# Expert tiles started from the counts of five chunks, with the last rows sent between the tiles

## The diff under test

The list of tiles is made three times instead of once (`tiles_listed`): twelve tiles that are full by the counts of chunks 0 to 4, eight more by the counts of chunks 0 to 6, and the rest by all. The sends count in a semaphore for each of the three stages, and the load of a stage's first tile waits for that stage's sends. The sends of chunks 6 and 7 are eight groups of four, put into Pool's loop ahead of tiles 0, 1, 3, 5, 7, 9, 11 and 13. Until tile 14 VectorE makes the low half that Pool made before. The list for the first stage stands in VectorE's queue after the work of chunk 5, the second after chunk 7, the third inside tile 2. TensorE waits for the last index, the last `m4_ln` and the last `rows5_high` ahead of the tiles. Loads are no longer in loops, some buffers lie elsewhere, the counting constants are set a few instructions later, and the norm of chunk seven of layer three moves in the queues of TensorE, ScalarE and VectorE to the end of its step. The hunks with renamed buffers and with that move on ScalarE and TensorE are left out.

```diff
+STAGES = [(0, 5, 0, 12), (5, 7, 12, 20), (7, NCH, 20, 40)]
+LATE = [(c, k, q) for c in (6, 7) for k in range(2) for q in range(2)]
+LATE_AT = (0, 1, 3, 5, 7, 9, 11, 13)
+POOL_FROM = 14
...
+        def stage_of(c):
+            return [g for g, (c0, c1, _, _) in enumerate(STAGES) if c0 <= c < c1][0]
...
+        def pool_low(t, k):
+            return k == 1 and t >= POOL_FROM
 
         def low_made(t, k):
-            if k in POOL_LOW:
-                return S("low5_pool"), t * len(POOL_LOW) + POOL_LOW.index(k) + 1
-            return S("low5"), t * len(DVE_LOW) + DVE_LOW.index(k) + 1
+            made = [(u, j) for u in range(t + 1) for j in range(NHB if u < t else k + 1)]
+            by_pool = sum(pool_low(u, j) for u, j in made)
+            if pool_low(t, k):
+                return S("low5_pool"), by_pool
+            return S("low5"), len(made) - by_pool
...
+            def load5(t, s):
+                g = [i for i, (_, _, t0, _) in enumerate(STAGES) if t0 == t]
+                if g:
+                    chunks = STAGES[g[0]][1] - STAGES[g[0]][0]
+                    for k in range(2):
+                        for q in range(2):
+                            sp.wait_ge(*when(f"sent_{k}_{q}_{g[0]}", 16 * 4 * chunks))
+                    sp.wait_ge(*when("tiles5", g[0] + 1))
+                    if g[0] == len(STAGES) - 1:
+                        sp.wait_ge(*when("slots_empty", 16 * (E + 1)))
+                if t >= 2:
+                    sp.wait_ge(*when("turned5", t - 1))
+                    sp.wait_ge(*when("ids5", t - 1))
+                row = sp.value_load(rows5t[0:1, t:t + 1], min_val=0, max_val=E * CAP + (EMPTY - 1) * SLOTS)
+                sp.dma_start(XS[s], slots_d[bass.ds(row, SLOTS), :].rearrange("(p i) v -> p i v", i=SUB)) \
+                    .then_inc(S(f"loaded_xs_{s}"), 16)
+
+            for t in range(2):
+                load5(t, t)
             sp.wait_ge(*when("pads5", 1))
             for e in range(E):
                 row = sp.value_load(pads5[0:1, e:e + 1], min_val=e * CAP, max_val=e * CAP + 2 * COLS)
                 sp.dma_start(slots_d[bass.ds(row, SLOTS), :].rearrange("(p i) v -> p (i v)", i=SUB),
                              empty[:, e, :]).then_inc(S("slots_empty"), 16)
-            sp.wait_ge(*when("slots_empty", 16 * (E + 1)))
-            for k in range(2):
-                for q in range(2):
-                    sp.wait_ge(*when(f"sent_{k}_{q}", 16 * 4 * NCH))
-            sp.wait_ge(*when("tiles5", 1))
-
-            def load5(t, s):
-                if later(t, 2):
-                    sp.wait_ge(*when("turned5", t - 1))
-                    sp.wait_ge(*when("ids5", t - 1))
-                row = sp.value_load(rows5t[0:1, bass.ds(t, 1)], min_val=0, max_val=E * CAP + (EMPTY - 1) * SLOTS)
-                sp.dma_start(XS[s], slots_d[bass.ds(row, SLOTS), :].rearrange("(p i) v -> p i v", i=SUB)) \
-                    .then_inc(S(f"loaded_xs_{s}"), 16)
-
-            for t in range(2):
-                load5(t, t)
-            for b in range(1, NT // ROUND):
-                for r in range(2):
-                    load5(b * 2 + r, r)
-            load5(NT - 1, 0)
+            for t in range(2, NT):
+                load5(t, t % 2)
...
             def send5(c, k, q):
-
+                g = stage_of(c)
                 if k == 1:
                     ns = slice(8 * c + 4 * q, 8 * c + 4 * q + 4)
-                    pool.wait_ge(*when(f"sent_0_{q}", 16 * 4 * (c + 1)))
+                    pool.wait_ge(*when(f"sent_0_{q}_{g}", 16 * 4 * (c - STAGES[g][0] + 1)))
                     nc.gpsimd.tensor_copy(dest5[:, ns], later5[:, ns]).then_inc(S("dest5_later"), 1)
                     pool.wait_ge(*when("dest5_later", 2 * c + q + 1))
                 for n in range(8 * c + 4 * q, 8 * c + 4 * q + 4):
                     pool.indirect_dma_start(
                         slots_d, bass.IndirectOffsetOnAxis(ap=index[:, k, n:n + 1], axis=0),
-                        rows5[:, n * RW:(n + 1) * RW], None).then_inc(S(f"sent_{k}_{q}"), 16)
+                        rows5[:, n * RW:(n + 1) * RW], None).then_inc(S(f"sent_{k}_{q}_{g}"), 16)
 
             pool.wait_ge(*when("dest5", 2))
-            for c in range(NCH):
+            for c in range(LATE[0][0]):
...
-                if t < NT:
-                    low5_pool(t, POOL_LOW[0])
+                if t in LATE_AT:
+                    c, k, q = LATE[LATE_AT.index(t)]
+                    pool.wait_ge(*chunk("rows5_low", c))
+                    pool.wait_ge(*chunk("index5_1", c))
+                    send5(c, k, q)
+                if t < NT and pool_low(t, 1):
+                    low5_pool(t, 1)
...
             l3_vector(1)
-            nc.vector.tensor_copy(before16, mat("before")).then_inc(S("counting"), 1)
-            nc.vector.memset(ones16, 1.0).then_inc(S("counting"), 1)
-            for i in range(2):
-                nc.vector.memset(VR[i][:, :, 128:129], 1.0).then_inc(S("counting"), 1)
-            link(nc.vector.tensor_copy(base5[0], vec("cap0", E)))
-            link(nc.vector.tensor_scalar(dest5f, mats[:, M["iota"], 0:64], vec("row0"), None, ALU.add))
-            nc.vector.tensor_scalar(later5, dest5f, float(2 * P * TILES), None, ALU.add).then_inc(S("dest5"), 1)
-            nc.vector.tensor_copy(max5, base5[0]).then_inc(S("dest5"), 1)
-
...
+            def tiles_listed(g):
+
+                chunks, (t0, t1), last = STAGES[g][1], STAGES[g][2:], g == len(STAGES) - 1
+                before, after = done5[g % 2], done5[(g + 1) % 2]
+                link(nc.vector.tensor_tensor(full5, base5[chunks % 2][0:1, :], vec("cap0", E)[0:1, :], ALU.subtract))
+                link(nc.vector.tensor_scalar(full5, full5, 1.0 / SLOTS,
+                                             ((SLOTS - 1) / SLOTS if last else 0.0) - 0.5 + 0.5 / SLOTS,
+                                             ALU.mult, ALU.add))
+                link(nc.vector.tensor_scalar(full5, full5, 2.0 ** 23, None, ALU.add))
+                link(nc.vector.tensor_scalar(full5, full5, -2.0 ** 23, None, ALU.add))
+                link(nc.vector.tensor_tensor(full5, full5, before[:, 0:E], ALU.subtract))
+                src, dst = full5, cum5a
+                for d in (1, 2, 4):
+                    link(nc.vector.tensor_copy(dst[:, 0:d], src[:, 0:d]))
+                    link(nc.vector.tensor_tensor(dst[:, d:], src[:, d:], src[:, 0:E - d], ALU.add))
+                    src, dst = dst, (cum5b if dst is cum5a else cum5a)
+                if not last:
+                    link(nc.vector.tensor_scalar(src, src, float(t1 - t0), None, ALU.min))
+                link(nc.vector.tensor_tensor(after[:, 0:E], before[:, 0:E], src, ALU.add))
+                link(nc.vector.tensor_tensor(after[:, 1:E], after[:, 1:E], src[:, 0:E - 1], ALU.subtract))
+                link(nc.vector.tensor_tensor(delta5, before[:, 1:E + 1], after[:, 0:E], ALU.subtract))
+                link(nc.vector.tensor_scalar(delta5, delta5, float(SLOTS), float(CAP), ALU.mult, ALU.add))
+                n = t1 - t0
+                cmp5, sum5t = (route[0:1, 160 * i:160 * i + n * E].rearrange("p (t e) -> p t e", e=E) for i in range(2))
+                tiles, at = mats[0:1, M["iota"], 0:n], slice(t0, t1)
+                link(nc.vector.tensor_tensor(cmp5, tiles.unsqueeze(2).broadcast_to([1, n, E]),
+                                             src.unsqueeze(1).broadcast_to([1, n, E]), ALU.is_ge))
+                link(nc.vector.tensor_reduce(exp5[:, at], cmp5, AX, ALU.add))
+                link(nc.vector.tensor_tensor(sum5t, cmp5, delta5.unsqueeze(1).broadcast_to([1, n, E]), ALU.mult))
+                link(nc.vector.tensor_reduce(rows5f[:, at], sum5t, AX, ALU.add))
+                link(nc.vector.tensor_scalar(sum5t[:, :, 0], tiles, before[:, 0:1], float(SLOTS), ALU.add, ALU.mult))
+                link(nc.vector.tensor_tensor(rows5f[:, at], rows5f[:, at], sum5t[:, :, 0], ALU.add))
+                nc.vector.tensor_copy(rows5t[:, at], rows5f[:, at]).then_inc(S("tiles5"), 1)
+                link(nc.vector.tensor_scalar(exp5[:, at], exp5[:, at], float(E - 1), None, ALU.min))
+                digits = exp5.rearrange("p (b r) -> p b r", r=ROUND)
+                bs = slice(t0 // ROUND, t1 // ROUND)
+                link(nc.vector.scalar_tensor_tensor(pack5[:, bs], digits[:, bs, 1], float(E), digits[:, bs, 0],
+                                                    ALU.mult, ALU.add))
+                link(nc.vector.tensor_scalar(pack5[:, bs], pack5[:, bs], float(E), None, ALU.mult))
+                if t0:
+                    link(nc.vector.tensor_tensor(pack5[:, bs], pack5[:, bs], digits[:, t0 // ROUND - 1:t1 // ROUND - 1, 1],
+                                                 ALU.add))
+                else:
+                    link(nc.vector.tensor_tensor(pack5[:, 1:t1 // ROUND], pack5[:, 1:t1 // ROUND],
+                                                 digits[:, 0:t1 // ROUND - 1, 1], ALU.add))
```

(99 more changed lines are left out.)

## The computation

```python
t = t + _L2_ffn_ref(_ln_t(t), ...)
t = t + _L3_attn_ref(_ln_t(t), ...)      # linear attention
t = t + _L3_ffn_ref(_ln_t(t), ...)       # the experts
...
logits = flat @ router_w.T
probs = jax.nn.softmax(logits, axis=-1)
topk_probs, topk_idx = jax.lax.top_k(probs, TOP_K)          # TOP_K = 2
...
h1 = jnp.einsum('nc,ehc->neh', flat, w1)                    # 64 -> 682
h3 = jnp.einsum('nc,ehc->neh', flat, w3)
h = jax.nn.silu(h1) * h3
y = jnp.einsum('neh,ech->nec', h, w2)                       # 682 -> 64
out = jnp.einsum('ne,nec->nc', gates, y)
```

## The kernel as it stood

| | us |
|---|---|
| median of three runs | 1106.0 |
| the profiled execution's own time | 1105.0 |
| its span | 1103.1 |
| TensorE busy | 903.9 (82%) |
| VectorE busy | 827.7 (75%) |
| Pool busy | 691.1 (63%) |
| row sends (L748), 128 | 127.6, 0.997 each |
| first and last row send begin at | 577.5 and 745.8 |
| result sends (L771), 156 | 190.4, 1.22 each |
| Pool's low halves (L783), 39 | 45.0, 1.15 each |
| VectorE's low halves (L1425), 156 | 107.9, 0.69 each |

### Its profile

How to read it: one execution, slowest core, us unless ns; L and a number is a source line. 1 busy time by engine, 2 the same in 40 slices (tenths; PEclk the granted TensorE clock), 3 DMA queues, 4 the chain that set the end, 5 groups by cost and what they waited for, 6 DMA issues and landing times.

```text
span 1103.1 us, 21208 instructions
## 1 busy us (share of the span) xinstructions
PE 903.9 (82%) x6566; PEld 513.8 (47%) x6566; DVE 827.7 (75%) x1700; ACT 692.1 (63%) x1286; POOL 691.1 (63%) x753
## 2 busy tenths in 40 slices
PE   4969999987999997788888876007999999999970
PEld 3445555543445763443445543003555555655540
DVE  7876666758875856788478886305999999999985
ACT  1855555545446655656576653006999999999975
POOL 2955555542778654377107777772888888887880
PEclk9989999998999999799899996557999999999995
DMA  5000000010002210001100000200111111111106
GB/s 224 0 3 1 2 1 1 1 44 29 1 1 90 78 42 0 1 2 44 48 1 26 26 25 26 65 25 27 32 37 34 37 33 33 37 33 37 32 24 232
DMA packets 25664, 39.59 MB, mean 36 GB/s; under 512 B 6420, under 2 KB 14488, under 8 KB 25304
## 3 DMA queue, kind: packets, MB, share of 16 engines
q1 hardware_dynamic: 16472, 28.86, 8.1%
q0 software_dynamic: 9088, 9.39, 2.8%
HBM read 24.76 MB, written 13.47 MB: 35 GB/s over the span
## 4 chain that ended last, share of the span: by engine, by line
PE 61%; DVE 14%; POOL 11%; issue 6%; ACT 5%; DMA 1%; SPq 0%; POOLq 0%; ACTq 0%; DVEq 0%
PE bank L2373 16%; PE bank L2349 9%; POOL slots L748 7%; PE bank L1839 6%; PE bank L1850 3%; PE bank L1916 2%; PE bank L1841 2%; PE bank L1864 2%; POOL stage L730 1%; DVE T L852 1%; PE bank L1933 1%; PE bank L2086 1%; PE bank L1867 1%; PE bank L2111 1%; PE bank L1958 1%
## 5 line engine op out<-in xcount | busy, mean ns | idle before, releaser
L2373 PE MATMUL bank<-stage,big 128*128 128x512 f16 (+1 forms) x858 | 225.6, 382 | 7.1 <-issue 4.0
L771 POOL DMA_INDIRECT results<-stage,small x156 | 190.4, 1221 | 43.3 <-issue 33.5
L748 POOL DMA_INDIRECT slots<-T,index x128 | 127.6, 997 | 86.4 <-DVE index L1311 48.4
L1410 DVE TENSOR_TENSOR T<-bank,T 128x512 f32<-128x512 f32 x195 | 134.0, 687 | 62.3 <-ACT T L1757 57.3
L1757 ACT ACTIVATE T<-bank 128x512 f32<-128x512 f32 x234 | 139.4, 596 | 26.4 <-PE bank L2373 19.9
L1739 ACT ACTIVATE stage<-T 128x512 f16<-128x512 f32 x234 | 146.3, 625 | 1.3 <-DVE T L1412 0.4
L2349 PEld LDWEIGHTS bank<-l2w,stage 128*128 128x128 f16 (+1 forms) x1716 | 109.0, 98 | 73.5 <-issue 38.8
L2349 PE MATMUL bank<-l2w,stage 128*128 (+1 forms) x1716 | 134.6, 219 | 5.5 <-DVE stage L1425 1.4
L1425 DVE TENSOR_TENSOR stage<-T,stage 128x512 f16<-128x512 f32 x156 | 107.9, 692 | 1.2
L2373 PEld LDWEIGHTS bank<-stage,big 128*128 (+1 forms) x858 | 77.8, 101 | 59.1 <-issue 17.5
L1482 ACT ACTIVATE stage<-stage 128x512 f32<-128x512 f32 x64 | 40.3, 630 | 77.5 <-DVE stage L877 77.5
(11 more groups left out here) (384 smaller groups left out, 2035.6 us busy)
## 6 DMA issues: line engine op xcount, KB each, us to landing
stage<-slots SPq DMA_DIRECT2D x39, 130.0 KB, 2.0
stage<-in_w3l SPq DMA_DIRECT2D x8, 373.0 KB, 3.1
stage<-in_w1l SPq DMA_DIRECT2D x8, 320.0 KB, 2.9
results<-stage,small POOLq DMA_INDIRECT x156, 2.5
T<-in_xw SPq DMA_DIRECT2D x4, 512.0 KB, 6.4
X<-in_xi SPq DMA_DIRECT2D x1, 2048.0 KB, 14.6
slots<-T,index POOLq DMA_INDIRECT x128, 2.2
X<-results SPq DMA_DIRECT2D x8, 256.0 KB, 5.6
```

The source lines that it names most:

```text
L748: pool.indirect_dma_start(slots_d, bass.IndirectOffsetOnAxis(ap=index[:, k, n:n + 1], axis=0), rows5[:, n * RW:(n + 1) * RW], None).then_i ...
L771: pool.indirect_dma_start(results_d, bass.IndirectOffsetOnAxis(ap=IDS[t % 4][:, i:i + 1], axis=0), Y5[t % 2][:, i, :], None).then_inc(S(f" ...
L1410: nc.vector.tensor_tensor(H5[q], bank[3 + q][:, :], S5[q], ALU.mult).then_inc(S("hid5"), 1)
L2373: mm = nc.tensor.matmul(to[0:m, :], big16[:, bass.ds(e * UPW + o, m)], XT[s], start=(v % 2 == 0), stop=(v % 2 == 1))
```

## Forecast, written ahead of the run

Pool's queue of 128 row sends was taken to bound the start; 53 us gained minus 3, 6, 6 and 2 gave 36 us, so 1069 us, with 1058 to 1083 holding it 8 times in 10.

## Measured

The edit saved 3.9% of the run time.

| | before | after |
|---|---|---|
| median, us | 1106.4 (1105.27 to 1107.87, 4 runs) | 1062.67 (1060.45 to 1064.58, 4 runs) |
| span of the profiled execution, us | 1103.1 | 1060.1 |

The ratio is 0.9606 with a 95% interval of 0.9589 to 0.9623: 43.7 us faster.

The account below looks back on a forecast made before the run.

Parts of the forecast that it names:

- The main cause: Before the first tile, TensorE stands idle some 55 us, waiting for 128 row sends on Pool's queue.
- a first turn near 698 us: TensorE's first tile: last index at 691.56, 6 for a listing, under 1 more; a gain of 53 us.
- the first listing: In VectorE's queue ahead of the last index: adds 6 us before the first turn.
- the moved norm of chunk seven: Norm moved within the queues of layer three: should cost nothing.
- The price after the start: Losses once tiles run, against the 53 us gained: 3, 6, 6 and 2 us.
- Second listing: On VectorE beside TensorE's first turn: costs about 3 us.
- Third listing: On VectorE inside tile 2: costs about 6 us.
- VectorE's 14 extra low halves: One subtraction of about 0.69 us a tile, 0.49 free; period grows 0.2 to 0.6, about 6 us in all.
- Pool's late sends: 32 sends over the first 14 tiles, 42 us, mostly hidden by double-buffered results; about 2 us remain.
- an average of 8.0 us a tile: Pool's work per tile with late sends and without its subtraction, against a period near 8.4 us.
- The prediction's rival: Late sends turn serial between tiles: 62 us lost against 53 gained, about 1115 us; slower by over 0.2% given 0.04.

## Afterwards

### Why the prediction was right in its size, and where its steps missed

**The main cause was named.** The prediction was that the 128 sends of rows hold back the first expert tile, that five chunks' sends end early enough, and that the last index then decides, with a first turn near 698 us and a gain of 53. The first turn came at 698.88, 52.0 us earlier, and the sends of five chunks had landed by 683.91, when the first load was issued. That this wait is the main cause of the 43.7 us gained was shown by putting it back: with the first load again behind all sends, the sends in one piece ahead of the tiles and everything else of the change kept, the kernel took 1106.43 us, a ratio of 1.0007 (0.9991 to 1.0024) to the kernel before. The Trainium skill, page "Perfetto Trace Analysis", section "Optimization Strategy", says that where the most-contended engine changes over time, interleaving the regimes may help. The traces agree: before, from 700 to 740 us Pool is the only engine that works (length, busy of TensorE, its weight loads, VectorE, ScalarE and Pool, granted clock, DMA share, GB/s):

```profile
700.00:740.00 40.00, 0.00 (x0) 0.00 (x0) 0.00 (x0) 0.00 (x0) 30.65 (x36) 0.50 0.11 37
```

After the change, the last 32 sends run beside TensorE's tiles.

**The first turn came near the forecast partly by luck: errors cancelled.** The prediction put 6 us for the first listing ahead of the last index, under 1 from there to the first turn, and nothing for the moved norm of chunk seven. In the traces, first index to last index grew by 7.7 us (115.7 to 123.4), and first norm to first index shrank by 6.7 (61.4 to 54.7): the norm's move accounts for 3.5 of it (it took 58.2 with that alone undone, where TensorE again stands 3.06 us at the centring of chunk seven), and the moved constants, with a group of the attention's instructions moved beside them, for 2.7 (60.9 with all of these moves undone). In the profiled execution of the changed kernel the stages ahead of that norm ended 3.95 us later, which the change doesn't explain. And from the last index to the first turn it took 2.3 us. "The moved norm should cost nothing" was too little said: from first norm to last index it saves about 3 us (178.3 us instead of 181.6). The medians of four runs don't show it (1062.67 us, and 1062.34 with the norm alone put back; 1066.76 with all the moves undone), so its size in the whole time is open.

**The price after the start was set at 17 us and measured 8.7.**
- Second listing, "about 3": 0.3 (tiles 0 and 1 took 9.20 and 8.33 us against 9.17 and 8.09). It ran from 698.13 to 703.72, while TensorE turned the first tile and began its products (granted clock 0.57 from 698 to 706 us).
- Third listing, "about 6": 7.2 (tile 2 took 15.24 us instead of 8.08). VectorE listed for 5.6 us and TensorE stood 5.5 us for it; the remaining 1.7 us fall where the granted clock was 0.50, from 728.2 to 732.2 us. The Trainium skill, page "TensorE: Matmul & The Clock Gate", section "What's actually happening", says the array is throttled by default and activity releases it. The trace agrees: four matmuls took 1.91 us right after the stop and 1.03 once the granted clock was 1.00.
- VectorE's 14 extra low halves, "about 6": 0.06 us a tile and 0.57 where Pool takes over again, 1.2 in all. This is the term most mis-sized. The prediction set a full 0.69 us against 0.49 free; but tiles 3 to 12 show VectorE busy 79.29 us where ten tiles without the extra low half show 76.12, 0.32 us more a tile, and the period rose from 8.08 to 8.14 only. In the kernel with all sends ahead of the first load, so with none between the tiles, the period was also 8.11 to 8.14, so the rise goes with VectorE's low half and not with the sends.
- Pool's late sends, "about 2": not seen. With them Pool's queue is full but for 0.57 us in two tiles, and the period is the one measured without them.

**The low half was taken for a cost, and three quarters of the gain hang on it.** The prediction counted its move to VectorE with 6 us against the change, and Pool's work as an average of 8.0 us a tile. With the low half left on Pool the kernel took 1095.25 us, 32.6 us more. With it left there but ahead of the sends in Pool's loop it took 1095.59, no less. In Pool's timeline four sends, four results and one copy of ids then stand between two low halves: 12.4 us in every second tile, against a period of 8.1. TensorE needs each low half within the tile, stood 4.45 us for it, and restarted at a granted clock of 0.50. The average misses this: in the other tile Pool waits 2.58 us for ScalarE's high half and can't work ahead. The prediction's rival, late sends that become serial between the tiles (42 us for them, about 1115 us in all), came about only in these two kernels, at some 33 us; moving the low half kept it away.

**Sending between the tiles is as necessary.** With the early load kept but all sends ahead of the tiles, the kernel took 1091.81 us: TensorE stood 33.48 us at tile 2, whose load waited for two copies of ids, 0.32 us, that stood behind the sends on Pool. So the early start without sends between the tiles was worth 15 us of the 44. Moving only those copies ahead of the sends was not run.

### What to carry to other kernels

When one engine's long queue holds back the first tile, ask which of its items that tile needs; but before spreading the rest between the tiles, move every short instruction that another engine needs within a tile off that queue, or it will stand behind them. Judge such a queue by the longest stretch between two of those short instructions, not by its busy share or its average per tile. A serial list of small instructions can cost more than its length: here the third listing, 5.6 us long, cost 7.2 where TensorE had to wait for it, and the second, 5.5 us long, 0.3 where it ran beside the first turn.

### What the runs showed of the hardware that was not expected

A stop of TensorE had a second price. In the changed kernel it stood 5.5 us at tile 2 and the granted clock was 0.50 in the 4 us afterwards, and in the kernel with the low half left on Pool, ahead of the sends, the same came after a stop of 4.45 us, as this window shows (length, busy of TensorE, its weight loads, VectorE, ScalarE and Pool, granted clock, DMA share, GB/s):

```profile
776.30:781.40 5.10, 5.05 (x30) 3.46 (x31) 2.68 (x4) 1.95 (x4) 4.11 (x4) 0.50 0.14 45
```

VectorE at 97% (79.29 us of 81.42) hardly delayed TensorE: one more instruction of 0.69 us a tile added 0.32 us to its busy time and 0.06 us to the tile. Its records overlap where they stand back to back: starts are 0.60 us apart, as at 716.18, 716.78 and 717.38 us in the changed kernel.
